# Attention pass of a graph network: GpSimd gathers some rows, ScalarE does the weighting

### Which function is being tuned?

```python
def reference(x, src, dst, edge_attr_64, edge_weight, edge_weight_n2, ...):
    edge_index = jnp.stack([src, dst])
    h = jnp.maximum(_layernorm(x, axis=-1), 0.0)
    x = x + _L0_gnn_ref(h, edge_attr_64, src, dst, ...)        # message network, sum by dst
    h = jnp.maximum(_layernorm(x, axis=-1), 0.0)
    x = x + _L1_gnn_ref(h, edge_index, edge_weight, edge_weight_n2, ...)
    h = jnp.maximum(_layernorm(x, axis=-1), 0.0)
    x = x + _L2_gnn_ref(h, edge_index, ...)                    # two mean aggregations
    h = jnp.maximum(_layernorm(x, axis=-1), 0.0)
    x = x + _L3_gnn_ref(h, ..., src, dst)                      # softmax attention by dst
    return x

def _L1_gnn_ref(h, edge_index, adj_v, deg_v, W, b, deg_coeff, coeff_param, scale_param):
    Wh = h @ W + b
    row, col = (edge_index[0], edge_index[1])
    sc = jax.nn.softplus(deg_coeff[0] * deg_v + deg_coeff[1])
    Wr = Wh[row]
    Wc = Wh[col]
    dot = jnp.sum(Wr * Wc, axis=-1)
    nr = jnp.sqrt(jnp.sum(Wr * Wr, axis=-1))
    nc = jnp.sqrt(jnp.sum(Wc * Wc, axis=-1))
    sim = dot / jnp.maximum(nr * nc, EPS)
    sim_pos = jax.nn.relu(sim)
    sim_neg = -jax.nn.relu(-sim)
    no_diag = (row != col).astype(Wh.dtype)
    base = adj_v * sc * no_diag
    prop_pos = jax.ops.segment_sum((base * sim_pos)[:, None] * Wc, row, num_segments=n_nodes)
    prop_neg = jax.ops.segment_sum((base * sim_neg)[:, None] * Wc, row, num_segments=n_nodes)
    coeff = jax.nn.softmax(coeff_param)
    scale = jax.nn.softplus(scale_param)
    return scale * (coeff[0] * prop_pos + coeff[1] * prop_neg + coeff[2] * Wh)
```

### Which lines change?

For the last two cells of each step (`LAST = 2`) the `far` gather on TensorE is left out. GpSimd fetches these rows with two indirect DMAs a step from a new f32 table in DRAM, `att_f`, into a ring of four buffers. The phase ahead stores that table, the grouping of the edges stores the node columns (`scol`), and VectorE makes node numbers of them once. The product becomes two instructions, of which the second reads the fetched rows and waits for them. The weighting goes from VectorE (one instruction a step) to ScalarE (one a cell). ScalarE copies the turned one-hots as 32-bit words instead of bf16 elements. The windows of `near` are loaded on two queues, five of seven by SyncE and two by GpSimd. The order of the stages on VectorE and ScalarE is new.

```diff
@@ -362,7 +364,7 @@
                 hS = pair("hS", [P, GT, D + 2]) if take == "sage2" else None
-                rest = rN if take == "msg" else xc
+                rest = pair("rest", [P, GT, D + 1]) if take == "msg" else xc
                 src_of = {"hN": hN, "tN": tN, "rN": rN, "hS": hS}
@@ -487,8 +489,9 @@
                     after(dve, "hi", g)
-                    if take != "msg":
-                        after(dve, "mid", g, 2)
+                    after(dve, "mid", g, 2)
+                    if take == "msg":
+                        after(dve, "pieces", g, 2)
                     done(dve.tensor_tensor(rest[s][:], whole(s), piece(g, 0), ALU.subtract), "rest")
@@ -514,7 +517,9 @@
                     after(dve, "own", g)
-                    after(dve, "pieces", g, 2)
+                    after(dve, "rest", g, 2)
+                    after(dve, "hi", g, 2)
+                    rows_left(dve, 1, s, turn)
                     hold(dve)
@@ -1231,11 +1236,12 @@
                 fields, ohslot = buf("fields", [P, JP, KF, NSB, 2], BF16), buf("ohslot", [P, JP, P, 2], BF16)
-                cols, ids, rows = buf("cols", [P, 2, NSB]), buf("ids", [P, 2 * NSB], BF16), buf("rows", [2 * NSB, P], BF16)
+                cols, ids, rows = buf("cols", [P, 3, NSB]), buf("ids", [P, 2 * NSB], BF16), buf("rows", [2 * NSB, P], BF16)
                 flat = lambda v: v.rearrange("p a s t -> p (a s t)")
...
                 NB = NSB * TG // 3
+                LEFT = 6 * 16
 
@@ -1275,8 +1281,9 @@
                     sp.dma_start(pair_rows[:, 1, bass.ds(g * P, P)], rows[b][NSB:2 * NSB, :]).then_inc(left[b], 16)
-                    sp.dma_start(dcol[bass.ds(g, 1)].rearrange("o p n -> p (o n)"), cols[b][:, 0, :]).then_inc(left[b], 16)
-                    sp.dma_start(bcol[:, bass.ds(g * NSB, NSB)], cols[b][:, 1, :]).then_inc(left[b], 16)
+                    sp.dma_start(scol[:, bass.ds(g * NSB, NSB)], cols[b][:, 0, :]).then_inc(left[b], 16)
+                    sp.dma_start(dcol[bass.ds(g, 1)].rearrange("o p n -> p (o n)"), cols[b][:, 1, :]).then_inc(left[b], 16)
+                    sp.dma_start(bcol[:, bass.ds(g * NSB, NSB)], cols[b][:, 2, :]).then_inc(left[b], 16)
 
@@ -1327,13 +1334,13 @@
                     act.wait_ge(S["routed"], at(g))
-                    act.wait_ge(left[b], turn * 80 + 80)
-                    act.activation(cols[b][:, 0, :], ps[:, 4 + b, NSB:2 * NSB], ACT.Copy)
+                    act.wait_ge(left[b], turn * LEFT + LEFT)
+                    act.activation(cols[b][:, 0:2, :].rearrange("p k s -> p (k s)"), ps[:, 4 + b, 0:2 * NSB], ACT.Copy)
                     act.activation(ids[b][:], ps[:, 4 + b, 0:2 * NSB], ACT.Copy).then_inc(S["ids"], 1)
...
                     act.wait_ge(S["turned"], at(g))
-                    act.wait_ge(left[b], turn * 80 + 80)
+                    act.wait_ge(left[b], turn * LEFT + LEFT)
                     act.activation(rows[b][:], ps[0:2 * NSB, 6, 0:P // 2].bitcast(BF16), ACT.Copy).then_inc(S["rows"], 1)
@@ -1513,15 +1520,18 @@
         WIN = NGR * 2 * 3 * W65
+        LAST, FRING = 2, 4
 
...
                 S = {n: scope.enter_context(nc.semaphore(f"att_{n}")) for n in
-                     "block ohT flip0 flip1 ohs0 ohs1 gathered taken prod dot guard recip sim pos neg weight v hi rest mid lo summed red added".split()}
+                     "sid nodes block ohT flip0 flip1 ohs0 ohs1 gathered taken prod dot guard recip sim pos neg weight v hi rest mid lo summed red added".split()}
                 rows_in = [scope.enter_context(nc.semaphore(f"att_rows_in{k}")) for k in range(4)]
                 win_in = [scope.enter_context(nc.semaphore(f"att_win_in{k}")) for k in range(QS)]
-                cols_in = scope.enter_context(nc.semaphore("att_cols_in"))
+                cols_in, nodes_in = (scope.enter_context(nc.semaphore("att_" + n)) for n in ("cols_in", "nodes_in"))
+                far_in, win_rest = gathered[0:FRING], gathered[FRING:2 * FRING]
+                assert QS == 2 * FRING and 2 * QS % FRING == 0
                 rounds = nc.values_load(rounds2_i[0:1, 0:1], min_val=1, max_val=NT * TG)
@@ -1544,6 +1554,16 @@
                         V = [keep[:, NGR * NSB + k * PC * D:NGR * NSB + (k + 1) * PC * D].rearrange("p (c d) -> p c d", d=D) for k in range(4)]
+                        lo_in = keep[:, NGR * NSB:NGR * NSB + QS * LAST * NSB].rearrange("p (q c s) -> p q c s", c=LAST, s=NSB)
+                        rest_at = NGR * NSB + 4 * PC * D
+                        first_of = keep[:, rest_at:rest_at + NSB]
+                        rest_at += NSB
+                        far_rows = [keep[:, rest_at + k * LAST * W65:rest_at + (k + 1) * LAST * W65].rearrange("p (c d) -> p c d", d=W65) for k in range(FRING)]
+                        rest_at += FRING * LAST * W65
+                        node = keep[:, rest_at:rest_at + NSB * QS * LAST].bitcast(I32).rearrange("p (s q c) -> p s q c", q=QS, c=LAST)
+                        rest_at += NSB * QS * LAST
+                        idx = [keep[:, rest_at + k * QS * LAST:rest_at + (k + 1) * QS * LAST].bitcast(I32) for k in range(2)]
+                        assert rest_at + 2 * QS * LAST <= NT * D and QS * LAST * NSB <= 4 * PC * D
                         ohT, ohs = buf("ohT", [P, 2, 2, PC * P], BF16), buf("ohs", [P, PC, SB], BF16, 4)
@@ -1555,9 +1575,45 @@
                             if isinstance(i, int) and i == 0 and s < QS:
-                                for g in range(q * PC, q * PC + m):
-                                    first = sp.value_load(gbase_i[0:1, g:g + 1], min_val=0, max_val=N)
-                                    sp.dma_start(near[:, g].rearrange("p h k d -> p h (k d)"), att[bass.ds(first, SB), :].rearrange("(h p) d -> p h d", p=P)).then_inc(win_in[q], 16)
+                                for g in range(q * PC, q * PC + m - LAST):
+                                    load_window(sp, g, win_in[q])
+
+                        def load_window(eng, g, signal):
+                            first = eng.value_load(gbase_i[0:1, g:g + 1], min_val=0, max_val=N)
+                            eng.dma_start(near[:, g].rearrange("p h k d -> p h (k d)"), att[bass.ds(first, SB), :].rearrange("(h p) d -> p h d", p=P)).then_inc(signal, 16)
+
+                        def pool_far(pool, i, s):
+                            b, q, n, m = place(i, s)
+                            if isinstance(i, int) and i == 0 and s < QS:
+                                if q >= FRING:
+                                    pool.wait_ge(win_rest[q - FRING], 16 * LAST)
+                                    hold(pool)
+                                for g in range(q * PC + m - LAST, q * PC + m):
+                                    load_window(pool, g, win_rest[q % FRING])
+                            if q == 0:
+                                pool.wait_ge(S["block"], b + 1)
+                            need(pool, S["prod"], n - FRING + 1)
+                            hold(pool)
+                            for k in range(LAST):
+                                pool.indirect_dma_start(far_rows[s % FRING][:, k, :], None, att_f, bass.IndirectOffsetOnAxis(
+                                    ap=idx[s // QS][:, q * LAST + k:q * LAST + k + 1], axis=0)).then_inc(far_in[s % FRING], 16)
+
+                        def load_nodes(act):
+
+                            most = (QS - 1) * PC * NSB
+                            whole = scol[:, 0:most].rearrange("p (q c s) -> p q c s", c=PC, s=NSB)[:, :, PC - LAST:PC, :]
+                            act.dma_start(lo_in[:, 0:QS - 1].rearrange("p q c s -> p q (c s)"), whole.rearrange("p q c s -> p q (c s)")).then_inc(nodes_in, 16)
+                            act.dma_start(lo_in[:, QS - 1].rearrange("p c s -> p (c s)"), scol[:, (NGR - LAST) * NSB:]).then_inc(nodes_in, 16)
+
+                        def dve_nodes(dve):
+
+                            dve.tensor_scalar(first_of, iota_f[:, 0:NSB], float(SB), -1.0, ALU.mult, ALU.add).then_inc(S["nodes"], 1)
+                            dve.wait_ge(nodes_in, 32)
+                            dve.wait_ge(S["nodes"], 1)
+                            flat = lo_in.rearrange("p q c s -> p (q c) s")
+                            dve.tensor_tensor(flat, flat, first_of.rearrange("p (o s) -> p o s", o=1).broadcast_to([P, QS * LAST, NSB]), ALU.add).then_inc(S["nodes"], 1)
+                            dve.wait_ge(S["nodes"], 2)
+                            dve.tensor_scalar(node.rearrange("p s q c -> p (q c) s"), flat, 0.0, None, ALU.max).then_inc(S["sid"], 1)
 
@@ -1565,6 +1621,7 @@
                             one = bass.ds(b, 1)
+                            act.activation(idx[k], node[:, one].rearrange("p o q c -> p (o q c)"), ACT.Copy)
                             act.activation(own[k][:, 0, :], base[:, :, one].rearrange("p g o -> p (g o)"), ACT.Copy, scale=coef[:, 10:11])
@@ -1587,14 +1644,28 @@
 
+                        def words(v):
+
```

(65 more changed lines are left out.)

### What did one profiled run look like?

The page is one execution under the profiler, slowest core; times in us unless marked ns, Lnnn a source line. Parts: engine busy times, 40 slices in busy tenths (PEclk is TensorE's granted clock), DMA queues, the critical chain, the costliest instruction groups (busy, mean ns, idle before and its releaser), DMA issues. The chain is left out here.

```text
span 8390.5 us, 245981 instructions
## 1 busy us (share of the span) xinstructions
PE 6659.9 (79%) x83002; PEld 5851.3 (70%) x83002; DVE 6743.1 (80%) x18117; ACT 3145.1 (37%) x6105; POOL 4244.1 (51%) x3898
## 2 busy tenths in 40 slices
PE   3777667767669999999969999699975777777776
PEld 2444566666659999999968888588864555555555
DVE  6999656556569999999978888688877888888886
ACT  1000111111136666666645666466642111111111
POOL 3888777777600000000005666366645777777774
PEclk7676888888879999999979999899985655656565
DMA  6322444444333333333324333233422222222222
GB/s 97 53 47 48 112 114 114 113 116 113 96 84 96 98 97 96 98 97 96 98 63 109 102 103 97 84 103 102 103 68 54 53 53 53 53 53 53 53 53 44
DMA packets 751762, 700.84 MB, mean 84 GB/s; under 512 B 408714, under 2 KB 559854, under 8 KB 751168
## 3 DMA queue, kind: packets, MB, share of 16 engines
q1 hardware_dynamic: 627600, 555.60, 24.0%
q0 software_dynamic: 122784, 138.07, 9.7%
q10 hardware_dynamic: 912, 0.20, 0.0%
HBM read 641.19 MB, written 52.27 MB: 83 GB/s over the span
## 5 line engine op out<-in xcount | busy, mean ns | idle before, releaser
L865 POOL DMA_INDIRECT soft_G<-soft,soft_idx x1568 | 1479.5, 944 | 514.6 <-issue 474.8
L1849 POOL DMA_INDIRECT sage_chunk_rows<-sage_rows,chunk_src x672 | 1050.3, 1563 | 663.1 <-PE ps L1884 407.7
L1893 ACT ACTIVATE sage_G<-ps 128x384 bf16<-128x384 f32 (+1 forms) x2100 | 1016.1, 484 | 671.9 <-PE ps L1904 670.3
L865 POOL DMA_INDIRECT msg_G<-msg_src,msg_idx x1127 | 1063.8, 944 | 354.0 <-issue 334.7
L722 POOL MEMSET acc<- 96x1280 f32 x30 | 34.4, 1163 | 2259.3 <-POOLq L2279 2060.1
L1822 DVE TENSOR_SCALAR sage_ohd<-iota,sage_cols 128x256 bf16<-128x256 bf16 x4116 | 918.2, 286 | 195.4 <-PE ps L1916 193.3
L1904 PE MATMUL ps<-T,sage_ohT 128*128 128x192 bf16 x8232 | 1042.0, 248 | 25.1 <-DVE sage_ohT L1816 23.9
L1916 PE MATMUL ps<-sage_G,sage_ohd 128*128 128x192 bf16 x8232 | 1020.7, 246 | 0.0
L1696 PE MATMUL ps<-att_far,att_ohT 128*128 128x65 bf16 x15582 | 927.7, 195 | 107.0 <-DVE att_ohT L1635 53.2
L1696 PE MATMUL ps<-acc,att_ohT 128*128 128x65 bf16 x15582 | 923.8, 194 | 0.1
L1696 PEld LDWEIGHTS ps<-att_far,att_ohT 128*128 128x128 bf16 x15582 | 680.4, 98 | 154.0 <-DVE att_ohT L1635 72.2
(11 more groups left out here) (483 smaller groups left out, 14211.8 us busy)
## 6 DMA issues: line engine op xcount, KB each, us to landing
sage_rows<-srow SPq DMA_DIRECT2D x336, 320.0 KB, 3.5
acc<-pair_rows SPq DMA_DIRECT2D x196, 448.0 KB, 3.8
att_rows<-pair_rows SPq DMA_DIRECT2D x147, 448.0 KB, 3.8
msg_edge<-edge_attr SPq DMA_DIRECT2D x196, 256.0 KB
msg_row<-dst_rows SPq DMA_DIRECT2D x196, 256.0 KB
soft_row<-dst_rows SPq DMA_DIRECT2D x196, 256.0 KB
soft_G<-soft,soft_idx POOLq DMA_INDIRECT x1568
sage_rows<-srow SPq DMA_DIRECT2D x84, 288.0 KB
```

Source lines behind the costliest of these rows:

```text
L865: eng.indirect_dma_start(B["G"][h][:, j, :], None, src_table, bass.IndirectOffsetOnAxis(ap=B["idx"][h][:, j:j + 1], axis=0)).then_inc(gath ...
L1849: pool.indirect_dma_start(chunk_rows[n % 2][:, j, :], None, sage_rows, bass.IndirectOffsetOnAxis(ap=chunk_src[:, n, j:j + 1], axis=0)).the ...
L1893: act.activation(G[s % RING][:, 0:m, :], ps[:, s % RING, 0:m * 3 * D].rearrange("p (c n) -> p c n", c=m), ACT.Copy).then_inc(S["taken"], 1)
```

### What were the times without the change?

| what | value |
|---|---|
| median of the timed runs | 8,390.43 us |
| the profiled execution's own time | 8,392.23 us |
| its span | 8,390.5 us |
| TensorE, VectorE, ScalarE, GpSimd busy | 79%, 80%, 37%, 51% of the span |
| attention pass, first to last gather matmul | 2,448 to 4,292 us |
| turns into one-hots, L1635, 1,792 columns, mean | 681 ns |
| product, L1647, 455 and 260 columns, mean | 627, 422 ns |
| copy of the `near` rows, L1580, 455 columns, mean | 550 ns |
| first and second piece, L1603 and L1608, 448 columns, mean | 572, 577 ns |
| GpSimd's indirect gathers elsewhere: L865, L1849, mean | 944, 1,563 ns |

### What was expected?

ScalarE was taken to decide the attention pass at 35.5 us a block, 1.5 less, so 74 us over 49 blocks, against about 14 us for extra stores and a slower start: 8,330 us, range 8,235 to 8,455.

### Faster or slower?

Slower: a run takes 2.6% more time than it did.

The changed kernel takes 8,610.42 us (median of 4 runs, 8,605.08 to 8,617.53), the kernel before in the same runs 8,390.38. The ratio is 1.0261, 95% interval 1.0249 to 1.0274: 220 us slower, where 60 us less was forecast.

What follows compares the result with a forecast made beforehand.

Steps and rivals of the forecast that it cites:

- the term for waits: Attention pass: ScalarE's waits for the matmuls of gather and sum lift its block from 34.2 to 35.5 us.
- ScalarE's work, 34.2 us a block: Attention pass: 25.7 us busy, 5.8 less for one-hots as words, plus 53 weightings at 0.27 us each.
- the rival sum: Attention pass, slower side: ScalarE needs 37.4 us a block, with waits 38.3, which is 1.3 more; slower 0.23.
- a weighting at 0.27 us: ScalarE, 64 columns with a scale per partition: a guess between a 213 ns plain copy and a 379 ns strided one.
- some 34.5: Attention pass: us a block that TensorE, losing about 3.0, and VectorE, losing 4.8 and regaining 1.1, would both allow.
- The rival named for slower: ScalarE's weightings cost 0.33 us each and do not overlap; kernel about 8,465 us; slower given 0.23.
- the gathers fit behind the step: Attention pass: GpSimd's two gathers a step, 944 to 1,563 ns each, fit behind the step.
- TensorE's relief: Attention pass: TensorE loses six gather matmuls for each of a block's 16 chosen cells, about 3.0 us a block.
- The start: Extra store of the phase ahead, the node columns and a slower start cost about 14 us.

### Why was the prediction wrong?

The prediction was 8,330 us, range 8,235 to 8,455. The changed kernel took 8,610.42 us, the kernel before 8,390.38.

**The main cause.** The change moved the weighting to ScalarE and placed VectorE's wait for ScalarE's first piece just ahead of the one-hots that TensorE's next gather needs. That closed a ring through three engines: sum, ScalarE's one-hot copies, middle piece, seven weightings and first piece, then VectorE's rest and next one-hots, then gather, turning and the next sum. It is about 10 us long and turns once in two steps, so a step took 5.19 us instead of 4.63 while no engine was over 83% busy. A block of eight steps took 41.55 us instead of 37.0. With the next one-hots made before that wait and nothing else changed (called the swapped kernel here) it took 35.07, and the kernel 8,283.41 us, 327 less than the changed kernel's 8,610.42 and 1.2% less than the kernel before (ratio 0.9880, 0.9864 to 0.9897). About a quarter of the 220 us, some 56 by my estimate, is TensorE's clock: its mean was 0.96 in the changed kernel, 1.00 before and 1.00 in the swapped kernel. Blocks with a clock of 1.00 took 40.5 us in the changed kernel, so the other 3.5 us a block are lost at full clock. With the stage orders of before and the weighting still on ScalarE the kernel took 8,500.36 us: that order has waits that close in another ring.

**The step that failed** was the term for waits. The prediction took ScalarE's work, 34.2 us a block, and added 1.3 us for its waits for gather and sum, which gave 35.5. The 1.3 is not worked out from anything, and the rival sum adds 0.9 for the same waits. In 1,600 us of the kernel before, which are 43.2 blocks, ScalarE waited 437 us for those two:

```profile
ACT att_C L1580 <- PE ps L1696: 260.1, 303, 2.0
ACT att_ohs L1594 <- PE ps L1725: 176.9, 280, 1.1
```

That is about 10 us a block, at a pace that the fuller engines set, TensorE at 97% and VectorE at 95%. How much of it would stay in the new order can't be read from there. The diff gave VectorE and ScalarE a new order of stages, and the waits belong to the order. In my judgement the orders in the diff, with the waits in the kernel's text, were enough to follow the ring, and the lengths in the trace of before to price it; the prediction did neither. In place of ScalarE's 35.5 us the ring set a block of 40.5 us at full clock, 41.55 with the clock's share.

**The work of each engine was judged nearly right.** The prediction put ScalarE at 34.2 us a block; it was 32.7. It put a weighting at 0.27 us, a guess between two instructions; seven of them took 1.77 us, 0.25 each, since the 342 ns of one overlap with the next. The Trainium skill, page "ScalarE: Activation LUTs", section "What ACT_TABLE_LOAD costs", states 186 ns plus 0.833 ns an element, about 93 ns more for each pointer operand, and an overlap of about 93 ns of successive ones. An estimate by these figures for 64 columns is 332 ns long and 239 apart; the trace agrees with 342 and about 250. The "some 34.5" us that TensorE and VectorE would allow is not what the prediction's terms give: 37.0 less 3.0 is 34.0 for TensorE, and 35.1 less 4.8 plus 1.1 is 31.4 for VectorE. With the ring cut, the kernel ran at 35.07 us a block, near the 35.5 forecast, but not because ScalarE decides alone: TensorE, VectorE and ScalarE were all 92 to 94% busy.

**The rival named for slower was the wrong one.** It had weightings of 0.33 us that do not overlap, and 8,465 us. The time came out slower, but not by ScalarE's load: its busy time a block was about the same in the slow kernel and in the swapped one, 32.7 and 32.2 us. The Trainium skill, page "Perfetto Trace Analysis", section "Optimization Strategy", says to find the gaps on the engine of interest and which semaphore blocks it. Here that tells the cases apart: TensorE waited 253.2 us for one-hots in 1,600 us of the changed kernel and 32.7 in the swapped one.

**That the gathers fit behind the step was right.** With GpSimd's gathers and the wait for them left out the kernel took 8,609.10 us, the same. GpSimd's gather took 1,106 ns on the mean, within the 944 to 1,563 taken.

**That TensorE's relief needs VectorE's was only half said.** With the weighting put back on VectorE and the orders of before, the gathers kept, the kernel took 8,399.93 us, 17 us more than the kernel before (8,383.18 beside it): VectorE is 96% busy, and 2.5 us a block less busy time on TensorE bring nothing.

**The start** was put at 14 us lost, with the extra stores. With the weighting put back it was a gain: the first gather came at 2,446.1 us against 2,448.1 before, and ScalarE's fourth copy of `far`, three blocks on, at 2,552.3 against 2,570.7, 18 us earlier. Which part of the change brings this was not separated. The first gather came at 2,459.6 us in the changed kernel, 11.5 us later than before, and at 2,449.8 in the swapped one, which has the same instructions ahead of it; so it varies by some 10 us. Neither decides anything.

### What carries over to other kernels?

When a diff reorders the stages on several engines, busy time alone does not price it. List for each engine what stands behind each wait, follow the waits from engine to engine until they come back to where they began, and divide the length of that ring by the steps that it spans. When no engine is near full (83% at most here) and the waits in the profile point round in a circle, try to put the work that the next engine waits for ahead of the wait, before taking work away from any engine.

### What was not expected of the hardware?

Copying bf16 pairs as 32-bit words from PSUM on ScalarE costs by the word: 596 ns for 512 words against 1,023 ns for 1,024 elements, 485 against 805 for three quarters of that. VectorE's one-hots, 681 ns before, took 698 to 704 ns on the mean beside GpSimd's gathers, 715 to 717 with the two stages swapped, and 681 again with the gathers left out; leaving them out gave the same time for the kernel. TensorE's waits came with a lower clock in the changed kernel: a mean of 0.96, and by my estimate 1.1 us more a block than at 1.00. With the ring cut it was 1.00.
